# Key planes on 128 partitions with two full-width score matmuls, and stores in groups of four tiles

### What is the reference?

```python
q = (x @ Wq + bq).reshape(1, B * N, H, hd)            # 16 heads of 32, 512 queries in all
kv = (cond @ Wkv + bkv).reshape(1, -1, 2, H, hd)      # 12808 keys and values
k, v = (kv[:, :, 0], kv[:, :, 1])
q = _fq_sym(q * scale, axis=-1)                        # rounded to 127 steps per row
k = _fq_sym(k, axis=-1)
v = _fq_sym(v, axis=2)                                 # scale: the largest |v| over all keys
attn = softmax(einsum('bhqd,bhkd->bhqk', q, k))
attn = _fq_unsigned(attn, axis=-1)
out = einsum('bhqk,bhkd->bhqd', attn, v)
```

### What does the change do?

Keys are loaded as two planes on 64 partitions each (`kA`, 128 partitions) and the third plane in two halves of the range (`kB`, 128 partitions); a head pair's scores are one matmul over 128 rows (planes 0 and 1, both heads) and one over 64 rows (plane 2), each 128 columns wide and accumulated. The ring has four ranges instead of three, the DRAM layout is plane-major, and the zero fill goes. Planes and values are stored in groups of four tiles; context loads stay at two tiles. To find room, the absolute values are no longer written by ScalarE: VectorE takes the largest absolute value of a group of four in one reduction; `kn`, `kd` and `r1` share or lose buffers, and scratch of other stages moves into a common area.

```diff
-        self.qT = self.sb(ctx, "qT", [P, H, C], BF16)
+        self.qT = self.sb(ctx, "qT", [P, NP, P], BF16)
-        self.kT3_d = nc.dram_tensor("kT3_d", [D, 3, KEYS], BF16, kind="Internal").ap()
+        self.kT3_d = nc.dram_tensor("kT3_d", [3, D, KEYS], BF16, kind="Internal").ap()
...
-    GT = 2
+    LG, GT = 2, 4
...
-            act.wait_ge(self.v_ready, t + 1)
-            if t >= 2:
-                act.wait_ge(self.v_maxed, t)
-            nc.scalar.activation(self.vabs[t % 2][0:n, :].rearrange("p (a d) -> p a d", a=NP), self.vt[g % 2][0:n, :, t % self.GT, :], ACT.Abs
-                                 ).then_inc(self.vabs_ready, 1)
...
-            nc.vector.tensor_tensor(self.vacc[0:n, :], self.vacc[0:n, :], self.vabs[t % 2][0:n, :], ALU.max).then_inc(self.v_maxed, 1)
+        t = j - 1
+        if 0 <= t < KT and t == self.group(t // self.GT)[-1]:
+
+            g, n, k = t // self.GT, self.rows(t), len(self.group(t // self.GT))
+            dve.wait_ge(self.v_ready, t + 1)
+            dve.wait_ge(self.v_maxed, g + 1)
+            top, acc = self.vtop[0:n, :], self.vacc[0:n, :]
+            st(nc.vector.tensor_reduce(top.rearrange("p (a d) -> p a d", a=NP), self.vt[g % 2][0:n, :, 0:k, :].rearrange("p a t d -> p a d t"), X, ALU.max,
+                                       apply_absolute_value=True))
+            nc.vector.tensor_tensor(acc, acc, top, ALU.max).then_inc(self.v_maxed, 1)
...
-                for h in range(H):
-                    last = nc.tensor.transpose(dst[:, h * C:(h + 1) * C], q3[:, h], env.identb[0:C, 0:C])
+                for p in range(NP):
+                    last = nc.tensor.transpose(dst[:, p * P:(p + 1) * P], q3[:, p], env.identb[:])
...
-    RING = 3
+    RING = 4
+    EARLY_RANGES = 3
+    STORED_EARLY = 5
...
     def load_keys(self, sp, n):
-        p, r = divmod(n, self.NR)
-        k0, k1 = self.RANGES[r]
-        src = self.env.kT3_d[p * 2 * HD:(p + 1) * 2 * HD].rearrange("(u d) a k -> (d a) u k", u=2)[:, :, k0:k1]
-        sp.dma_start(self.kT[0:3 * HD, n % self.RING, :, 0:k1 - k0], src).then_inc(self.k_loaded[n % self.RING], 16)
+        (p, r), i = divmod(n, self.NR), n % self.RING
+        (k0, k1), half, rows = self.RANGES[r], self.RANGE // 2, slice(p * 2 * HD, (p + 1) * 2 * HD)
+        for a in range(2):
+            sp.dma_start(self.kA[a * 2 * HD:(a + 1) * 2 * HD, i, 0:k1 - k0], self.env.kT3_d[a, rows, k0:k1]).then_inc(self.k_loaded[i], 16)
+        for a in range(2):
+            b0, b1 = k0 + a * half, min(k0 + (a + 1) * half, k1)
+            if b0 < b1:
+                sp.dma_start(self.kB[a * 2 * HD:(a + 1) * 2 * HD, i, 0:b1 - b0], self.env.kT3_d[2, rows, b0:b1]).then_inc(self.k_loaded[i], 16)
+            else:
+                sp.sem_inc(self.k_loaded[i], 16)
...
-        i, at = (p * self.NR + k0 // self.RANGE) % self.RING, k0 % self.RANGE
-        for u in range(2):
-            last = self.env.nc.tensor.matmul(dst[u * C:(u + 1) * C, 0:n], self.env.qT[:, 2 * p + u, :], self.kT[:, i, u, at:at + n], start=True, stop=True)
-        return last
+        i, at, half = (p * self.NR + k0 // self.RANGE) % self.RING, k0 % self.RANGE, self.RANGE // 2
+        side = slice(at // half * 2 * HD, (at // half + 1) * 2 * HD)
+        self.env.nc.tensor.matmul(dst[:, 0:n], self.env.qT[:, p, :], self.kA[:, i, at:at + n], start=True, stop=False)
+        return self.env.nc.tensor.matmul(dst[:, 0:n], self.env.qT[side, p, :], self.kB[side, i, at % half:at % half + n], start=False, stop=True)
```

More of the change, by code:

```diff
@@ L210 @@
     SPLITS, RAW = 3, 3
-    GROUPS = -(-KT // GT)
+    LOADS, GROUPS = -(-KT // LG), -(-KT // GT)
     def __init__(self, env, ctx):
@@ L215, in __init__ @@
         self.kbank, self.vbank, self.kTbank = env.bank[0:2], env.bank[2:4], env.bank[4]
-        GT = self.GT
+        GT, LG = self.GT, self.LG
         def sb(name, shape, dt=F32):
@@ L222, in sem @@
             return env.sem("kv_" + name)
-        self.raw = [sb(f"ctxT{i}", [P, ND, GT * P]) for i in range(self.RAW)]
+        self.raw = [sb(f"ctxT{i}", [P, ND, LG * P]) for i in range(self.RAW)]
         self.c_hi, self.c_lo = ([sb(f"ctxT_{n}{i}", [P, ND, P], F32R) for i in range(self.SPLITS)] for n in ("hi", "lo"))
@@ L227, in __init__ @@
         self.k3 = sb("k3", [P, 2, 3, ND, GT * P], BF16)
-        self.kn, self.kd = [sb(f"kn{i}", [P, D]) for i in range(2)], [sb(f"kd{i}", [P, D]) for i in range(2)]
+        self.kn = [sb(f"kn{i}", [P, D]) for i in range(3)]
         self.ks = [sb(f"ks{i}", [P, 2, H]) for i in range(2)]
-        self.r1 = [sb(f"r1{i}", [P, ND, P]) for i in range(2)]
+        self.r1 = sb("r1", [P, ND, P])
         self.vt = [sb(f"values{i}", [P, NP, GT, 2 * HD]) for i in range(2)]
-        self.vacc, self.vabs = env.vmax, [sb(f"vabs{i}", [P, D]) for i in range(2)]
+        self.vacc, self.vtop = env.vmax, sb("vtop", [P, D])
         self.w_loaded, self.bias_loaded = [sem("w_k_loaded"), sem("w_v_loaded")], sem("bias_loaded")
@@ L241, in __init__ @@
         self.k_stored, self.v_stored = [sem("k_stored0"), sem("k_stored1")], [sem("v_stored0"), sem("v_stored1")]
-        self.vabs_ready, self.v_maxed, self.step = sem("vabs_ready"), sem("v_maxed"), sem("step")
+        self.v_maxed, self.step = sem("v_maxed"), sem("step")
         self.st = None
@@ L250, in group, with loaded_with @@
         return range(g * self.GT, min((g + 1) * self.GT, KT))
+    def loaded_with(self, g):
+        return range(g * self.LG, min((g + 1) * self.LG, KT))
     def width(self, g):
@@ L257, in in_group, with in_load @@
         return slice(k * P, k * P + self.rows(t))
+    def in_load(self, t):
+        k = t % self.LG
+        return slice(k * P, k * P + self.rows(t))
     def load(self, sp, g):
-        w, i, k0 = self.width(g), g % self.RAW, g * self.GT * P
+        w, i, k0 = sum(self.rows(t) for t in self.loaded_with(g)), g % self.RAW, g * self.LG * P
         if g >= self.RAW:
-            sp.wait_ge(self.lo_made, self.group(g - self.RAW)[-1] + 1)
+            sp.wait_ge(self.lo_made, self.loaded_with(g - self.RAW)[-1] + 1)
         sp.dma_start(self.raw[i][:, :, 0:w], self.env.ins["ctxT"].rearrange("(c p) k -> p c k", p=P)[:, :, k0:k0 + w]).then_inc(self.raw_loaded[i], 16)
@@ L280, in sync @@
     def sync(self, sp, j):
-        GT, v_d, kT3_d = self.GT, self.env.v_d, self.env.kT3_d
-        if j % GT == 0 and j // GT + self.RAW < self.GROUPS:
-            self.load(sp, j // GT + self.RAW)
+        GT, LG, v_d, kT3_d = self.GT, self.LG, self.env.v_d, self.env.kT3_d
+        if j % LG == 0 and j // LG + self.RAW < self.LOADS:
+            self.load(sp, j // LG + self.RAW)
         if j < KT and j == self.group(j // GT)[-1]:
@@ L295, in sync @@
             for a in range(3):
-                sp.dma_start(kT3_d[:, a, :].rearrange("(g p) k -> p g k", p=P)[:, :, g * GT * P:g * GT * P + self.width(g)],
+                sp.dma_start(kT3_d[a].rearrange("(g p) k -> p g k", p=P)[:, :, g * GT * P:g * GT * P + self.width(g)],
                              self.k3[:, g % 2, a, :, 0:self.width(g)]).then_inc(self.k_stored[g % 2], 16)
@@ L336, in tensor @@
             for g in range(ND):
-                last = nc.tensor.transpose(self.kTbank[:, g * P:g * P + n], self.kd[t % 2][0:n, g * P:(g + 1) * P], ident[0:n, 0:n])
+                last = nc.tensor.transpose(self.kTbank[:, g * P:g * P + n], self.kn[t % 3][0:n, g * P:(g + 1) * P], ident[0:n, 0:n])
             last.then_inc(self.kT_full, 1)
@@ L348, in scalar_split @@
     def scalar_split(self, act, t):
-        g = t // self.GT
+        g = t // self.LG
         act.wait_ge(self.raw_loaded[g % self.RAW], 16 * (g // self.RAW + 1))
@@ L360, in scalar_begin @@
             self.env.nc.scalar.copy(self.w_hi[:, :, f], w_raw[:, :, f]).then_inc(self.w_hi_ready, 1)
-            for t in (range(self.GT), range(self.GT, self.FIRST))[side]:
+            for t in (range(self.LG), range(self.LG, self.FIRST))[side]:
                 self.scalar_split(act, t)
@@ L384, in scalar @@
             act.wait_ge(self.r1_ready, t + 1)
-            nc.scalar.copy(self.k3[:, g % 2, 1, :, self.in_group(t)], self.r1[t % 2][:, :, 0:n]).then_inc(self.mid_ready, 1)
+            nc.scalar.copy(self.k3[:, g % 2, 1, :, self.in_group(t)], self.r1[:, :, 0:n]).then_inc(self.mid_ready, 1)
     def gpsimd_split(self, pool, t):
-        g, n = t // self.GT, self.rows(t)
+        g, n = t // self.LG, self.rows(t)
         pool.wait_ge(self.hi_made, t + 1)
-        self.env.nc.gpsimd.tensor_tensor(self.c_lo[t % self.SPLITS][:, :, 0:n], self.raw[g % self.RAW][:, :, self.in_group(t)],
+        self.env.nc.gpsimd.tensor_tensor(self.c_lo[t % self.SPLITS][:, :, 0:n], self.raw[g % self.RAW][:, :, self.in_load(t)],
                                          self.c_hi[t % self.SPLITS][:, :, 0:n].bitcast(F32), ALU.subtract).then_inc(self.lo_made, 1)
@@ L404, in gpsimd @@
             n = self.rows(j)
+            heads = self.kn[j % 3][0:n, :].rearrange("p (h d) -> p h d", h=H)
             pool.wait_ge(self.kn_ready, j + 1)
```

(67 more changed lines are left out.)

16 lines of the change are left out of this document (4 added, 12 removed).

### Where does the old version spend its time?

The page is one execution under the profiler, slowest core; times in us unless marked ns, Lnnn a source line. Parts: engine busy times, 40 slices in busy tenths (PEclk is TensorE's granted clock), DMA queues, the critical chain, the costliest instruction groups (busy, mean ns, idle before and its releaser), DMA issues. The chain is left out here.

```text
span 1453.1 us, 19049 instructions; the slowest of 8 cores (1430.7 to 1453.1 us)
## 1 busy us (share of the span) xinstructions
PE 1211.0 (83%) x6707; PEld 786.2 (54%) x6707; DVE 960.2 (66%) x2001; ACT 521.4 (36%) x821; POOL 535.5 (37%) x457
## 2 busy tenths in 40 slices
PE   5899989989999989979699999457676675798857
PEld 3575655755767766566466666134343352266622
DVE  3786675775876875396555568478776782578841
ACT  2242322422333423223222243137666671541001
POOL 2353433443455544234244444255444431051100
PEclk9999999999999999999899999557777787899979
DMA  8999999999987495547999967989999977897000
GB/s 240 220 225 239 253 202 248 234 229 231 202 173 194 117 221 102 102 101 182 251 246 247 250 147 131 202 218 264 239 236 235 241 197 204 306 306 242 1 4 4
DMA packets 262605, 286.56 MB, mean 197 GB/s; under 512 B 32296, under 2 KB 196648, under 8 KB 262384
## 3 DMA queue, kind: packets, MB, share of 16 engines
q1 hardware_dynamic: 248832, 259.12, 76.4%
q10 hardware_dynamic: 13680, 26.23, 6.2%
HBM read 219.61 MB, written 65.71 MB: 196 GB/s over the span
## 5 line engine op out<-in xcount | busy, mean ns | idle before, releaser
L318 PE MATMUL banks<-kv_w_hi,kv_ctxT_hi 128*128 128x512 f32 x808 | 339.3, 420 | 22.4 <-POOL kv_ctxT_lo L392 16.3
L318 PE MATMUL banks<-kv_w_hi,kv_ctxT_lo 128*128 128x512 f32 x808 | 320.0, 396 | 0.0
L318 PE MATMUL banks<-kv_w_lo,kv_ctxT_hi 128*128 128x512 f32 x808 | 319.9, 396 | 0.0
L408 POOL TENSOR_TENSOR kv_kd<-kv_kn,kv_ks 128x512 f32<-128x512 f32 (+1 forms) x101 | 105.9, 1049 | 337.9 <-DVE kv_kn L453 337.9
L318 PEld LDWEIGHTS banks<-kv_w_hi,kv_ctxT_hi 128*128 128x128 f32 x808 | 154.2, 191 | 87.2 <-issue 59.6
L392 POOL TENSOR_TENSOR kv_ctxT_lo<-kv_ctxT,kv_ctxT_hi 128x512 fp32r<-128x512 f32 (+1 forms) x101 | 136.4, 1350 | 145.5 <-ACT kv_ctxT_hi L354 145.3
L318 PEld LDWEIGHTS banks<-kv_w_hi,kv_ctxT_lo 128*128 128x128 f32 x808 | 154.1, 191 | 35.7
L1650 POOL TENSOR_TENSOR ca_values<-ca_values,ca_v_scale_inv 128x1088 f32<-128x1088 f32 (+1 forms) x48 | 119.5, 2494 | 145.8 <-DMA ca_values<-v_d 133.5
L318 PEld LDWEIGHTS banks<-kv_w_lo,kv_ctxT_hi 128*128 128x128 f32 x808 | 154.8, 192 | 28.3 <-issue 1.0
L385 ACT CAST kv_k<-kv_r 128x512 bf16<-128x512 f32 (+1 forms) x101 | 62.1, 615 | 296.9 <-DVE kv_r L461 296.9
L1470 PE MATMUL banks<-common,qT 128*64 128x512 bf16 (+1 forms) x416 | 87.1, 512 | 93.6 <-DMA common<-kT_d 58.5
(11 more groups left out here) (398 smaller groups left out, 1898.1 us busy)
## 6 DMA issues: line engine op xcount, KB each, us to landing
kT_d<-kv_k SPq DMA_DIRECT2D x150, 256.0 KB, 10.1
common<-kT_d SPq DMA_DIRECT2D x48, 768.0 KB, 10.9
kv_ctxT<-ctxT SPq DMA_DIRECT2D x50, 512.0 KB, 9.4
v_d<-kv_values SPq DMA_DIRECT2D x50, 512.0 KB, 10.0
common<-ctxT SPq DMA_DIRECT2D x24, 1024.0 KB, 16.5
common<-ctx ACTq DMA_DIRECT2D x48, 512.0 KB
ca_values<-v_d SPq DMA_DIRECT2D x40, 544.0 KB, 7.8
common<-L_ffn_Wg SPq DMA_DIRECT2D x8, 1024.0 KB, 9.7
```

Source lines behind the costliest of these rows:

```text
L318: last = self.env.nc.tensor.matmul(bank, a[:, c, :], b[:, c, f], start=c == 0 and m == 0, stop=c == ND - 1 and m == 2)
L408: nc.gpsimd.tensor_tensor(self.kd[j % 2][0:n, :].rearrange("p (h d) -> p h d", h=H), self.kn[j % 2][0:n, :].rearrange("p (h d) -> p h d", ...
```

### How fast was the old version?

| | before |
|---|---|
| time, median of two runs | 1458.78 us |
| profiled execution: time / span of its slowest core | 1454.88 / 1453.1 us |
| TensorE busy, whole span | 1211.0 us (83%) |
| VectorE / ScalarE / GpSimd busy | 66% / 36% / 37% |
| DMA, mean over the span | 197 GB/s |
| DMA, highest of the page's 40 slices | 306 GB/s |
| moved in 915 to 1180 us (cross attention) | 62.44 MB, mean packet 3.5 KB |

### What was predicted before the run?

TensorE was taken to bound the projections up to about 915 us, transfers cross attention. From 1458.8 us, less 18 for store groups, plus 3 for the last group, less 25 for cross attention, gave 1419 us, range 1388 to 1448.

### What happened to the run time?

Change in run time: +1.7%.

The changed kernel took 1503.56 us (median of 13 runs, 1477.06 to 1570.74), the kernel before 1462.24 us (12 runs). The ratio of the two is 1.0171, 95% interval 1.0116 to 1.0226: slower, by some 25 us; whether by more than 2% is open.

A forecast was written before the change was run, and what follows sets the result against it.

The forecast's parts named there:

- the projections are bound by TensorE: Up to about 915 us, TensorE sets the pace with the projections, busy 790 of 836 us at clock 0.98.
- groups of four give about 18 us back: Projections: larger store groups and pieces recover about 18 of the 28.8 us that transposes wait for VectorE.
- the larger last group costs 3 us: End of the projections: the last store group is larger, perhaps 3 us lost.
- loads onto 128 partitions would move 306 instead of 203 GB/s: Cross attention: key loads at 203 GB/s on 96 partitions reach 306 on 128; the 62 MB then need 204 us.
- the 25 us that the forecast took off for this: Cross attention: with faster key loads the stage ends near 240 us instead of 265, 25 less.
- the full-width matmuls add about 60 us to TensorE, taken in its idle time: Cross attention: full-width score matmuls follow each other instead of overlapping; TensorE's busy time rises from 170 to some 230 us.
- A rival named beside the forecast: Cross attention: TensorE keeps the low clock and sets a 3.3 us chunk, not 2.8; 1482 us, no own chance.
- 15 us less ahead of it: Ahead of cross attention: 18 us back from groups of four, 3 us lost to the larger last group.

### Why was the prediction wrong?

**The cause.** The changed kernel is slower because its second score matmul reads 64 partitions between matmuls that read 128. The weight load then no longer runs beside the matmul ahead, and score matmuls start 0.54 us apart at half clock and 0.32 at full clock, instead of 0.43 and 0.22. A chunk of 1024 keys costs TensorE 3.44 us at half clock, where it was 2.39 us before, and more than the 2.8 us in which the transfers bring its 0.66 MB of keys and values at 236 GB/s. So wherever the clock is at 1.2 GHz, TensorE sets the pace of cross attention. With zeros added so that the second matmul reads all 128 partitions, everything else in the stage left as changed, it took 250.8 us instead of 273.2 (254.7 before the change), and the kernel 1458.76 and 1471.7 us, on a chip on which the kernel before took 1478.43 to 1499.49. With the reverse edit, 64 rows in the second matmul of a kernel that had run as fast as the one before (two full-width score matmuls over 128 rows, one after the other, on the old loads: 0.9998 times before), the time rose to 1.029 times that of before on the same chip, and the stage from 256.5 to 287.0 us. Both of these kernels ran on a second chip, the 273.2 and 256.5 us are from others. The granted clock in the stage was also lower with the 64-row matmuls, 0.64 to 0.71, than with full-width matmuls of 128 rows throughout, 0.88, so more chunks ran at half clock; how much of the loss is the pause itself and how much the lower clock, no run separates. The Trainium skill, page "TensorEngine Tiling (Array Packing)", section Key Properties, says that "Mode switching requires drain: Changing tiling mode (not just tile) drains the TensorE". If a matmul over 64 rows counts as another mode, each change between 128 and 64 rows costs a pause by that rule; the trace agrees with such a pause, 0.11 us at each of four switches a chunk.

**That the projections are bound by TensorE** was right: 793 of 836 us busy, 790 before.

**That groups of four give about 18 us back** failed. ScalarE's wait for the plane stores did vanish (62.0 us to none), but the transposes' wait only went from 28.8 to 26.1 us, the longest from 11.3 to 4.7. What now delays VectorE's share of a tile seems, by the trace, to be the reduction over a group of values, 3.73 us on average, 3.88 us a little ahead of a 3.54 us stall at the last full group; VectorE's busy time up to 900 us rose from 574 to 615 us. No run took this reduction away. The prediction followed the old wait and did not ask what else the change put on VectorE, the engine that the transposes wait for. The groups alone measured 1.0019 times before (0.9968 to 1.0071). That holds for one chip: on a second one, where stores in groups of two kept ScalarE waiting for 79 us instead of 44 on the first (means of the cores, two kernels with the same stores), the last projection started at 923.8 us with groups of two and at 899.2 with groups of four, so there the expected gain may be real.

**That the larger last group costs 3 us** was near: from the last projection matmul to the start of cross attention it is 22.7 us with the groups alone and 20.9 before (means of the cores). In the changed kernel it is 27.9 us, which includes the slower early scores, and cross attention started at 923.5 us instead of 918.4.

**That loads onto 128 partitions would move 306 instead of 203 GB/s** failed. With TensorE relieved by leaving out one score matmul, the stage still moved 240 GB/s, as before (238), at a share near 1. The 203 had been worked out on the assumption that values move at 306, the rate of another stage with other transfers; no row showed it. Ring, pieces and partitions changed, the rate did not, and the 25 us that the forecast took off for this were never there. The Trainium skill, page "DMA: Bandwidth & Descriptors", section Rules for kernel authors, says that two transfers to disjoint halves of the partitions share the same engines, so that splitting brings nothing; loads made of halves moved 247 GB/s at a DMA share of 1.01 here, which fits, but no run loads the same keys in one transfer onto all 128.

**That the full-width matmuls add about 60 us to TensorE, taken in its idle time,** failed, although TensorE's busy time did go from 170 to 233 us on core 5 and 245 on core 7: that number is luck. With 128 rows throughout, on the old loads, the same columns raised it only from 170 to 177 us (at a clock of 0.86 instead of 0.72), they really were taken in idle time, and the time was 0.9998 times that of before. What the forecast left out, without a reason, is the pause at each change between 128 and 64 rows. A rival named beside the forecast had TensorE keep the low clock, the scores cost 0.9 us more per chunk and a chunk become TensorE's at 3.3 us, with 1482 us for it. Its number came near, 3.44 us a chunk and some 25 us over the 1462.24 of before, but in part for another reason: at half clock the full width by itself costs 0.57 us a chunk (2.39 to 2.96), and the row switches the other 0.48 (to 3.44). The rival got no chance of its own; its 1482 us lie within 2% of before, outside the stated range. The stage had stood at a clock of 0.72 before the change, so the price at half clock was no corner case.

**The sum.** From its first to its last transposition cross attention became 18.5 us longer on the mean of the cores, and it started 5.1 us later; the mean span of the cores grew by 23.2 us (1443.8 to 1467.0). Forecast were 25 us less for the stage and 15 us less ahead of it. The step that failed most is the 25 us for cross attention: the transfers moved 240 GB/s and not 306, and TensorE, which was to take the wider scores in its idle time, was held up by the pauses at its row switches until it set the pace at half clock.

### What carries over to other kernels?

When a matmul is reshaped, keep the number of rows the same as in the matmuls around it, and fill with zero weights rather than read fewer partitions: here 512 columns over 128 rows took 0.43 us at half clock, and each switch between 128 and 64 rows another 0.11. Price TensorE at the clock that the stage really has, and ask at that clock who is next to bind. Before crediting a layout with a faster transfer, show a row in which the same transfer moves faster; a rate from another stage is not one. Before calling a change worthless, ask whether the wait that it removes is as long everywhere: the plane stores, in the same groups of two, held ScalarE for 44 us on one chip and for 79 on another.

### What did the runs show of the hardware?

- The granted clock did not follow how busy TensorE was. On core 7 of the changed kernel TensorE was busy all of every 10 us stretch from 1000 to 1190 us at a clock of 0.50. With the same columns and 128 rows throughout, it was busy 0.68 to 0.69 of the stage at a mean clock of 0.88; with 64-row matmuls in between, 0.89 to 0.93 at 0.64 to 0.71. In the front part it was busy 793 of 836 us at 0.98, and on core 5 of the changed kernel, with the same row switches, 24.3 of 30 us at 1.00 (1050 to 1080 us). Why a saturated TensorE stays at 1.2 GHz here is open; the runs show only that the kernels with the row switch have it most.
- This makes the loss uneven. In one execution the core with the clock at 0.78 took 256.2 us for the stage and the core at 0.55 took 305.4, and the slowest core is the time.
- Serial matmuls of 128 columns cost nothing against overlapping pairs of 64 (256.5 and 254.7 us for the stage), as the transfers set the pace of both (236 and 238 GB/s). The clock came out higher, 0.88 against 0.77; why is open.
- The same store code met slower transfers on the second chip than on the first: the plane stores in groups of two took 13.2 us there from issue to landing, against 10.7 (medians of 100 to 400 us, core 3).
- VectorE's maximum of absolute values over 128x2048 elements with a strided inner axis took 3.86 us, against 4 x 0.69 us, worked out from a single reduction of 128x512 with a contiguous one (0.69 us).
